# Layer 1's two norms and projection in one block, with unread TensorE products in some waits

## What was changed

The three blocks before `attend1` become one. In it each engine's order is by tile and by half of the tokens: the second norm's factors are made two tiles at a time, ScalarE (not VectorE) normalizes the rows, gamma and beta come as columns from HBM, and TensorE begins with the first half's query and key while the second half's norms go on. Query and key are also made of three products of high and low parts. The weights of the projection (1.25 MB) and the position table are loaded in `route0`, split in `experts0` by ScalarE and GpSimd in four parts, and the two functions of the slope and a load of the square root's table are moved there. `idle_products` puts products of the identity, whose result nothing reads, into TensorE's program: 16 at the start of `experts0`, 12 in the new block, 28 in `route1`. `route1` no longer waits at its end for the store of the shares to land; the first gather in `experts1` does.

```diff
+def idle_products(pe, out, ident, n):
+    for _ in range(n):
+        pe.matmul(out[:, 0:P], ident[:], ident[:], start=True, stop=True)
...
+                pw.load(sp)
...
+                    if -AHEAD <= b <= 0:
+                        idle_products(pe, y_ps, load.ident, (4, 2, 2, 3)[b + AHEAD])
...
+                        if b == -1:
+                            idle_products(pe, y_ps, load.ident, 5)
...
+                    if 4 <= b < 8:
+                        k, cols = pw.part(b - 4)
+                        act.wait_ge(pw.w_loaded, 16)
+                        act.activation(pw.hi[:, k, cols], pw.w[:, k, cols], ACT.Copy).then_inc(pw.hi_done, 1)
+                pw.slope_log(act, eps_col)
...
+                pw.slope_parts(dve)
...
+                    if 9 <= m < 13:
+                        n = m - 9
+                        k, cols = pw.part(n)
+                        pool.wait_ge(pw.hi_done, n + 1)
+                        pool.tensor_tensor(pw.lo[:, k, cols], pw.w[:, k, cols], pw.hi[:, k, cols], ALU.subtract).then_inc(pw.lo_done, 1)
...
+class ProjectWeights1:
...
+    def load(self, sp):
+        sp.dma_start(self.pm[:], self.src["pos_mult"].to_broadcast([P, 1])).then_inc(self.rest_loaded, 16)
+        sp.dma_start(self.ln_cols[:], self.src["ln_cols"]).then_inc(self.rest_loaded, 16)
+        sp.dma_start(self.bias[:], self.src["rel"]).then_inc(self.rest_loaded, 16)
+        sp.dma_start(self.w[:], self.src["expand_t"]).then_inc(self.w_loaded, 16)
...
+def project1(nc, norm_sems, x_res, scale, shift, stats, mv, eps_col, ident, pw, hm, qT, kT, value, catT, mask_b):
...
+        def turn_bank(t, k):
+            return ps[4 + k] if t % 2 else ps[6 + k]
+        def qk_bank(j, c):
+            return ps[4 * c + j]
+        def v_bank(t):
+            return ps[2 + t] if t < HT else ps[t - HT]
+        def l_banks(c, n):
+            return (ps[2 * n], ps[2 * n + 1]) if c == 0 else (ps[4 + 2 * n], ps[5 + 2 * n])
+                def shifted(t):
+                    if t >= 6:
+                        dve.wait_ge(hm_done, t - 5)
+                    dve.scalar_tensor_tensor(z[t % 6][:], x_res[:, t, :], mv[:, t, 0:1], scale, ALU.subtract, ALU.mult).then_inc(z_done, 1)
+                def normed(t):
+                    dve.wait_ge(z_done, t + 1)
+                    dve.scalar_tensor_tensor(hm[:, t, :], z[t % 6][:], rstd2[:, t:t + 1], shift, ALU.mult, ALU.add).then_inc(hm_done, 1)
+                    dve.wait_ge(hm_done, t + 1)
+                    tile_stats(dve, norm_sems, norm3, hm[:, t, :], stats, mv2, t)
+                def factors(g):
+                    two = slice(2 * g, 2 * g + 2)
+                    dve.wait_ge(std3_done, g + 1)
+                    dve.reciprocal(rstd3[:, two], std3[:, two]).then_inc(rstd3_done, 1)
+                    dve.wait_ge(rstd3_done, g + 1)
+                    dve.scalar_tensor_tensor(nmr3[:, two], mv2[:, two, 0], -1.0, rstd3[:, two], ALU.mult, ALU.mult).then_inc(nmr3_done, 1)
+                def fold(t):
+                    dve.wait_ge(turned, t + 1)
+                    dve.tensor_scalar(hT[:, 1, t * P:(t + 1) * P], turn_bank(t, 1)[:, 0:P], pw.ln_cols[:, 0, 1:2], pw.ln_cols[:, 1, 1:2],
+                                      ALU.mult, ALU.add).then_inc(fold1_done, 1)
+                def low(c):
+                    dve.wait_ge(h_hi_done, c + 1)
+                    dve.tensor_tensor(h_lo[:, :, half(c)], hT[:, :, half(c)], h_hi[:, :, half(c)], ALU.subtract).then_inc(h_lo_done, 1)
+                def qk_rest(c):
+                    for j in range(2):
+                        rows = slice(QK1, 2 * QK1) if j else slice(2 * QK1, 3 * QK1)
+                        dve.wait_ge(qk_hi, 2 * c + j + 1)
+                        part = (kT if j else qT)[rows, half(c)]
+                        dve.scalar_tensor_tensor(part, qk_bank(j, c)[rows, :], 1.0 if j else QK1 ** -0.5, part,
+                                                 ALU.mult, ALU.subtract).then_inc(qk_copied, 1)
+                def values(c):
+                    for t in range(HT * c, HT * (c + 1)):
+                        dve.wait_ge(v_gate, t + 1)
+                        dve.tensor_tensor(value[:, t, :], gate_v[t % 2][:], v_bank(t)[:, 0:D], ALU.mult).then_inc(v_done, 1)
+                def linears(c):
+                    for n in range(2):
+                        dve.wait_ge(l_gate, 2 * c + n + 1)
+                        dve.tensor_tensor(catT[:, n, half(c)], gate_l[n][:], l_banks(c, n)[0][:], ALU.mult).then_inc(l_done, 1)
+                dve.wait_ge(pw.rest_loaded, 48)
+                for t in range(4):
+                    shifted(t)
+                dve.wait_ge(std2_done, 1)
+                dve.reciprocal(rstd2[:], std2[:]).then_inc(rstd2_done, 1)
+                dve.wait_ge(rstd2_done, 1)
+                normed(0)
+                normed(1)
+                normed(2)
+                factors(0)
+                normed(3)
+                shifted(4)
+                factors(1)
+                shifted(5)
+                fold(0)
+                fold(1)
+                normed(4)
+                fold(2)
+                fold(3)
+                normed(5)
+                low(0)
+                factors(2)
+                shifted(6)
+                normed(6)
+                shifted(7)
+                normed(7)
+                fold(4)
+                factors(3)
+                fold(5)
+                qk_rest(0)
+                fold(6)
+                fold(7)
+                low(1)
+                values(0)
+                dve.wait_ge(pos_step, 1)
+                dve.wait_ge(pos_ln, 2)
+                dve.tensor_tensor(pos_s[:, 1:2], pos_s[:, 0:1], pos_l[:], ALU.add).then_inc(pos_step, 1)
+                dve.wait_ge(pos_step, 2)
+                dve.tensor_scalar(pw.bias[:], pw.bias[:], pos_s[:, 1:2], None, ALU.mult).then_inc(pos_step, 1)
+                dve.wait_ge(pos_step, 3)
+                dve.tensor_tensor(pw.bias[:, T - P:T], pw.bias[:, T - P:T], mask_b[:], ALU.add).then_inc(pos_step, 1)
+                linears(0)
+                qk_rest(1)
+                values(1)
+                linears(1)
...
+                act.activation(std2[:], mv[:, :, 1], ACT.Sqrt, bias=eps_col[:]).then_inc(std2_done, 1)
+                act.wait_ge(pw.rest_loaded, 48)
+                deviation(0)
+                deviation(1)
+                scaled(0)
+                scaled(1)
+                for t in range(4):
+                    fold(t)
+                high(0)
+                deviation(2)
+                scaled(2)
+                deviation(3)
+                fold(4)
+                fold(5)
+                scaled(3)
+                qk_high(0)
+                fold(6)
+                fold(7)
+                high(1)
+                value_gates(0)
+                linear_gates(0)
+                qk_high(1)
+                value_gates(1)
+                linear_gates(1)
...
+                def qk(j, c):
+                    product(qk_bank(j, c)[0:3 * QK1, :], (pw.hi, pw.lo), slice(3 * j * QK1, 3 * (j + 1) * QK1),
+                            (h_hi, h_lo), half(c)).then_inc(qk_ready, 1)
+                pe.wait_ge(nmr3_done, 1)
+                idle_products(pe, ps[0], ident, 4)
+                for t in range(4):
+                    turn(t)
+                    idle_products(pe, ps[0], ident, (0, 2, 0, 6)[t])
+                pe.wait_ge(pw.lo_done, 4)
+                pe.wait_ge(h_lo_done, 1)
+                qk(0, 0)
+                qk(1, 0)
+                turn(4)
+                turn(5)
+                values(0)
+                turn(6)
+                turn(7)
+                values(1)
+                pe.wait_ge(fold0_done, NT)
+                pe.wait_ge(fold1_done, NT)
+                values(2)
+                values(3)
+                pe.wait_ge(qk_copied, 2)
+                linear(0, 0)
+                pe.wait_ge(v_done, 2)
+                linear(0, 1)
+                pe.wait_ge(h_lo_done, 2)
+                pe.wait_ge(v_done, 4)
+                qk(0, 1)
+                qk(1, 1)
+                for t in range(HT, NT):
+                    values(t)
+                pe.wait_ge(qk_copied, 4)
+                linear(1, 0)
+                linear(1, 1)
...
+                idle_products(pe, idle_ps, ident, 24)
                 pe.wait_ge(comb_done, 1)
                 for n in range(NT):
                     mm = pe.transpose(turn_ps[n // 4][0:NE1, (n % 4) * P:(n % 4 + 1) * P], comb[:, n, :], ident[:])
                     if n % 4 == 3:
                         mm.then_inc(comb_turned, 1)
+                idle_products(pe, idle_ps, ident, 4)
...
-                sp.wait_ge(shares.stored, 16)
...
-                        pool.wait_ge(shares.rows_loaded, 16)
+                        if c == 2:
+                            pool.wait_ge(shares.rows_loaded, 16)
+                            pool.wait_ge(shares.stored, 16)
...
```

(151 more changed lines are left out.)

77 lines of the change are left out of this document (11 added, 66 removed).

## The program it belongs to

```python
h = _layernorm(x) * (1 + ca) + sa                 # layer 1, per feature scale and shift
x = x + ga * _L1_attn_ref(h, ...)
# in _L1_attn_ref:
mu, var = x.mean(-1), x.var(-1)
h = (x - mu) * rsqrt(var + 1e-05) * ln_gamma + ln_beta
fused = einsum('bsd,ed->bse', h, expand)
query, key_, linear, pre_gelu = ...               # columns of fused: 32, 32, 512, 512
geglu = linear * gelu(pre_gelu, approximate=False)
geglu_local, value = geglu[..., :256], geglu[..., 256:]
scores = query @ key_.T * scale + mask            # mask = softplus(pos_mult) * rel where causal, else -inf
...
# in _L1_ffn_ref: softmax(flat @ gate_w.T) over 8 experts, the best 2 of them, then gated products
```

## Baseline

| | |
|---|---|
| time, median of 3 runs | 851.26 us (850.46 to 851.57) |
| profiled execution | 853.08 us, its span 851.3 us |
| TensorE busy | 751.7 us (88%) |
| VectorE, ScalarE, GpSimd busy | 550.8, 378.1, 379.4 us |
| mean granted TensorE clock | 0.942 of full speed |

### Profiler output for the unedited kernel

One profiled execution on the slowest core, in us unless ns is written; L12 is line 12 of the kernel. 1 busy time (PEld: TensorE's weight loads), 2 busy tenths in 40 slices (PEclk: granted clock), 3 DMA queues, 4 the chain that ended last, 5 costly groups with the idle time before them and its releaser, 6 DMA issues. The chain is left out here.

```text
span 851.3 us, 15252 instructions
## 1 busy us (share of the span) xinstructions
PE 751.7 (88%) x5158; PEld 648.9 (76%) x5172; DVE 550.8 (65%) x1286; ACT 378.1 (44%) x808; POOL 379.4 (45%) x385
## 2 busy tenths in 40 slices
PE   5899999999999999999899748984597975999996
PEld 4678999999998988999799525663275864888885
DVE  4577777777777777776577577656644843455554
ACT  4465666666665665666632222221443223323221
POOL 1477777677677677775100021202101303455551
PEclk9899999999999999999999769998598995899999
DMA  9100000000000000000200728871101000233331
GB/s 319 53 11 10 10 10 9 9 3 7 9 9 9 9 9 9 1 2 1 82 20 26 200 79 258 276 212 27 69 1 62 1 2 2 76 129 116 102 99 50
DMA packets 25602, 50.83 MB, mean 60 GB/s; under 512 B 4553, under 2 KB 16201, under 8 KB 24914
## 3 DMA queue, kind: packets, MB, share of 16 engines
q1 hardware_dynamic: 23058, 41.80, 15.9%
q0 software_dynamic: 2496, 8.39, 3.2%
HBM read 48.05 MB, written 2.13 MB: 59 GB/s over the span
## 5 line engine op out<-in xcount | busy, mean ns | idle before, releaser
L604 PE MATMUL o_ps<-wv_t,ckv 128*128 128x128 f32 x1152 | 152.1, 277 | 4.7 <-DVE outT L660 4.7
L604 PEld LDWEIGHTS o_ps<-wv_t,ckv 128*128 128x128 f32 x1152 | 138.5, 192 | 10.9 <-issue 10.4
L748 POOL TENSOR_SCALAR wide<-wide,rinv 128x128 f32<-128x128 f32 (+7 forms) x128 | 96.0, 750 | 99.9 <-DVE rinv L645 99.7
L705 ACT ACTIVATE wide<-s_ps,nmax 128x128 f32<-128x128 f32 (+7 forms) x128 | 95.0, 742 | 49.8 <-DVE nmax L652 48.4
L652 DVE CUSTOM_DVE_ANT_0 s_ps<-s_ps,mask_w 128x128 f32<-128x128 f32 (+7 forms) x128 | 96.8, 756 | 12.5 <-PE s_ps L581 9.7
L729 POOL TENSOR_TENSOR ckvT<-tok_T 128x512 f32<-128x512 f32 x64 | 82.6, 1291 | 10.9 <-DVE tok_T L633 10.9
L594 PE MATMUL t_ps<-ident,wide 128*128 128x128 f32 x576 | 83.9, 273 | 1.8 <-POOL wide L748 1.5
L739 POOL TENSOR_TENSOR qk_lo<-ckvT,qk_hi 128x512 fp32r<-128x512 f32 x64 | 82.1, 1284 | 6.4 <-ACT qk_hi L671 6.4
L692 ACT ACTIVATE wv_t<-t_ps 128x512 f32<-128x512 f32 (+3 forms) x128 | 66.0, 515 | 39.7 <-PE t_ps L594 39.0
L594 PEld LDWEIGHTS t_ps<-ident,wide 128*128 128x128 f32 x576 | 69.2, 140 | 12.7 <-POOL wide L748 3.1
L581 PE MATMUL s_ps<-qk_hi 128*128 128x256 f32 (+2 forms) x192 | 76.2, 397 | 1.2 <-ACT wo L710 0.7
(11 more groups left out here) (324 smaller groups left out, 1853.5 us busy)
## 6 DMA issues: line engine op xcount, KB each, us to landing
e_up<-in_w_up SPq DMA_DIRECT2D x16, 768.0 KB, 5.5
e_dn<-in_w_dn SPq DMA_DIRECT2D x16, 384.0 KB, 6.9
wu<-in_w_up SPq DMA_DIRECT2D x14, 256.0 KB, 3.4
w_qk<-in_wq_split SPq DMA_DIRECT2D x16, 128.0 KB, 2.2
wo<-in_wo_p SPq DMA_DIRECT2D x1, 2048.0 KB, 13.2
wd<-in_w_dn SPq DMA_DIRECT2D x14, 128.0 KB, 2.9
outT<-in_L_wmod SPq DMA_DIRECT2D x3, 512.0 KB, 5.8
wide<-in_wmod_p SPq DMA_DIRECT2D x1, 1536.0 KB, 6.2
```

The costliest lines, as they stand in the source:

```text
L604: mm = pe.matmul(o_ps[:, 0:P], ckv[:, kb, :], probsT[tv % 2][:, kb, :], start=(kb == 0), stop=(kb == tv))
L705: act.activation(out, view, ACT.Exp, bias=nmax[:, i % 4:i % 4 + 1], scale=-1.0, accum_out=rowsum[:, i % 4:i % 4 + 1]).then_inc(exp_done, 1)
L748: pool.tensor_scalar(p, p, rinv[:, t1 % 4:t1 % 4 + 1], 1.0, ALU.mult, ALU.mult).then_inc(norm_done, 1)
```

## On the chip

The kernel now needs 1.4% less time.

The changed kernel takes 837.64 us (median of 4 runs, 836.09 to 841.16) against 850.86 us for the kernel before. The ratio is 0.9856, with a 95% interval of 0.9818 to 0.9893, so 9.1 to 15.5 us of 850.86 (1.07% to 1.82%) are saved. The profiled execution took 837.5 us, its span is 835.6 us.

The account below looks back on a forecast made before the run. No engine was taken as full: the blocks run one behind the other, and TensorE's work counts once the first half is ready. Block 10 us, routing and last experts 3.7, layer 0's experts nil: 13.7 us saved, 837.6 us, between 832 and 844.

Parts of the forecast that it names:

- The block saves 10 us: New block, first scaling to first attention score: about 45.5 us instead of 55.65, saving 10 us.
- 13 us of start: New block until the first half is ready: six tiles' shift, norm and statistics, two folds, a low part on VectorE; about 13 us.
- 32.5 us of work: New block from there: values and linear part 23 us, query and key 5.5, transposes, half clock 2, last gating 1.5.
- the 2 us of half clock for query and key: New block: some 2 us lost at half clock while TensorE's clock climbs.
- Routing and last experts save 3.7 us: Layer 1's routing and last experts: moved store wait and higher clock, less the unread products' overrun, save 3.7 us.
- 2 from the store: End of route1: no longer waiting there for the store gives 2 us.
- 3.2 from the clock: Last transposes of route1 and start of experts1: full instead of half clock gives 3.2 us.
- 1.5 of overrun: route1: the 24 unread products, starting at half clock, overrun their gap by an estimated 1.5 us.
- Layer 0's experts take the same: experts0: early clock gives at most 1 us, which 1.75 MB of earlier loads may take back; nil.
- The strongest way to a slower kernel: Loads cost 6.5 us, products overrun by 4.4, block saves only 5, store 2: 855.2 us; slower by over 0.2%, chance 0.02.

## Afterwards

### Why the prediction was right, and where it was not

I forecast 837.6 us; 837.64 were measured. That the two agree so closely is luck. The saving was put at 13.7 us from the median of 851.26 known then; it came out at 13.2 from 850.86, with an interval of 9.1 to 15.5 us, and terms that were off by up to 2 us made up for each other. The mechanism held.

The main cause is the new block: by the traces 9.85 us of the gain, from 55.65 to 45.80 us. What mainly makes it is that TensorE starts on the first half of the tokens, 13.15 us into the block, while the norms of the second half still run; before, it started at 20.74 us, behind all norms. With the changed kernel's halves put one behind the other, TensorE started at 22.10 us, the block took 54.08 us, and the kernel 845.65 us, 8.0 us more by the medians and 6.2 by the ratios: 8.3 of the 9.85 us were gone, an estimated 1.8 of them by the half clock at which its first nine products ran. The part from TensorE's start on also got shorter, by 2.26 us (34.91 to 32.65), and 2.0 of them are the clock: without the twelve unread products in the block that part took 34.63 us. Query and key, now made of narrower products, take 5.6 us of TensorE instead of 9.25. No run took this out alone; it is within the 1.57 us that the block kept without the overlap.

- **The block saves 10 us, as 13 us of start and 32.5 us of work.** Right in both sums: 13.15 and 32.65. Within the start, VectorE made four folds and not two, at 0.40 us each. Within the work, the values and the linear part took 23.0 us (forecast 23) and query and key 5.6 (5.5). One term was wrong, the 2 us of half clock for query and key. The products came 0.23 us apart, at a granted clock of 1.00, because the unread products ahead of them had raised it. Without those twelve products they came 0.43 us apart and the stage took 2.0 us more. By what stands under "Part 1: The HAM clock gate" in "TensorE: Matmul & The Clock Gate" of the Trainium skill, the engine is at 1.2 GHz by default and sustained activity releases 2.4 GHz; the trace agrees, with 0.43 and 0.23 us for the same product on either side of the rise. In place of my 2 us stood three smaller things: a wait of 0.9 us for the second half's folds, which have to leave the banks that the values go to; 1.2 us for the four transposes, for which the sum had left 0.5; and 1.8 us from the last product to the first score instead of 1.5. The forecast also laid the 9.25 us of query and key in the kernel before on the half clock; the granted clock over 611.7 to 621.3 us was 0.75, so only a part of them ran at 0.50.
- **What I had not priced: the early weights.** I counted the block's start from the norms alone. That holds only because the projection's weights lie loaded and split. With their load and split put into the block, the copies ahead of the folds, the first product came at 16.54 us and the block took 51.55 us, 5.75 more. The whole kernel took 841.31 us, which is 2.1 us (by the ratios) to 3.7 us (by the medians) more and not clear of noise. Neither part does it alone: early weights with the halves in sequence gave 1.57 us of the block, the halves with late weights 4.10, both together 9.85.
- **Routing and last experts save 3.7 us: 2 from the store, 3.2 from the clock, less 1.5 of overrun.** The sum was 3.95 by the traces, the terms were each off. With the wait for the store moved and no unread products, these stages took 1.34 us less than before (145.67 to 144.33): that is the store's term, smaller than the 2 us. Of the 2.88 us for which TensorE waited ahead of the last experts, 1.47 stayed, so the store was half of that wait and not most of it. The clock gave 3.6 us: the last experts took 125.37 instead of 128.19 us, and the way from the transposes to them 2.55 instead of 3.35. The overrun took 1.0 back (the transposes came at 13.80 against 12.79 us), so the unread products gave 2.6 us net. Put alone into the kernel before, this part took 3.4 us off by the median (1.7 to 5.0) and 3.0 by the trace; there the overrun was 1.9 us.
- **Layer 0's experts take the same, as an early clock of at most 1 us is taken back by the early loads.** The part of the step that is settled: the early clock gives 0.9 us to the first blocks of weights (16.81 against 17.72 us), the early load and split of the weights take at most 0.8 us of the whole stage (94.30 against 93.46 us without them, within what such kernels differ), and leaving the unread products out moved the stage's end by 0.5 us the other way. What stays open is the stage as a whole: 97.6 us in the profiled execution before, 93.5 to 94.4 in the six kernels with the new block. Neither the unread products there nor the load and split of the projection's weights make it by themselves, as the stage stayed short with each of them taken out. The kernel before with its buffers moved had 94.30 us in its profile but 851.22 us as its median, a ratio of 1.0001 (0.9986 to 1.0016). So two kernels with the same instructions and the same median showed 97.6 and 94.3 us there (TensorE waited 5.6 and 2.3 us for weights), and one profile of each kernel can't price it. The block and the later stages, 13.8 us, already account for the 13.2 us between the medians, so the forecast did not need it.
- **The strongest way to a slower kernel** was that the early loads hold layer 0's experts back by 6.5 us, the unread products never raise the clock and overrun by 4.4 us, and the block stalls and saves only 5 us. No part of it happened: by the traces the loads took 0.8 us at most, the clock rose, and the block saved 9.85 us. Of the overrun, 1.0 to 1.9 us were seen.

### What to carry to other kernels

When one engine idles through a whole preparing stage, ask for the earliest time at which a part of its work could start, and list all that this part needs: here the data in halves gave 4.1 us of the block, the weights loaded and split ahead 1.6, and both together 9.9. Price unread work ahead of a stage by what the stage takes at either clock (here 0.43 against 0.23 us a product), take off what it overruns, and expect the overrun to differ by a microsecond from kernel to kernel. Put it right ahead of the stage: with the same twelve unread products the clock was back at half when TensorE had waited three times, 2.9 to 3.1 us each, behind them. A difference of 3 us in a stage that waits for weights from HBM is not a cause until timed runs show it.

### What the runs showed of the hardware

- The clock's rise is not at a fixed product. The same 24 unread products, as 48 records behind the same 32 logits records, took 7.14 us in the changed kernel and 8.05 us in the kernel before with the routing and the last experts changed alone. Of the first twelve query and key products in the new block, nine were 0.43 us apart with the halves in sequence, eleven without unread products and all twelve with the weights split in the block. In the kernel before, where no unread products follow the 6.96 us of logits products, the whole stretch up to the transposes was at a granted clock of 0.50:

```profile
705.60:718.40 12.80, 6.96 (x32) 6.90 (x32) 5.00 (x35) 3.45 (x3) 6.34 (x3) 0.50 0.00 1
```

- VectorE slows beside GpSimd. With GpSimd subtracting the weights' high part (1,508 ns for each 128x608 part), VectorE's low part of two operands took 1,814 instead of 1,226 ns, and one of the six fused norm steps, which also read two operands, took 1.33 instead of 0.47 us. "SBUF — State Buffer" of the Trainium skill, under "Who interferes with whom", says that a VectorE instruction with two inputs in SBUF contends with a GpSimd instruction that reads SBUF; this trace agrees, as the GpSimd instructions read two tensors and ran from 596.47 to 602.41 us, beside the whole norm step and the first 0.7 us of the low part.
- A load of ScalarE's tables is 1.28 us here, and in the changed kernel the first activation behind it follows at once:

```profile
611.43 1.28 ACT L1464 ACT_TABLE_LOAD   x1
612.72 0.66 ACT L1464 ACTIVATE gate_v<-p_ps 128x256 f32<-128x256 f32 x2
```

"ScalarE: Activation LUTs" of the Trainium skill, under "What ACT_TABLE_LOAD costs", has 1,283 ns for the load, as here, and a drain of some 1,380 ns besides. The activation ahead of this load started at 610.35 and took 1.06 us, so it ended at 611.41, and no such gap shows on either side; the measurement decides.
